# Values and denominators of a step issued between the next step's two blocks of scores

## The edit

Within a step, the call of `values` for the step before now stands ahead of the second `key_scores`. The row scores given to that second block and the third group of row scores move along with their places in the program: they now come behind the values. The other engines' programs are the same.

```diff
                 key_scores(b, j, 2 * u, (nb, 1 - j, one))
                 if u == 0 and nb is not None:
                     key_transposes(nb, 1 - j)
-                key_scores(b, j, 2 * u + 1, (nb, 1 - j, two))
                 if u:
                     values(b, u - 1)
                 elif not first:
                     values(b - 1, STEPS - 1)
+                key_scores(b, j, 2 * u + 1, (nb, 1 - j, two))
                 row_scores(nb, 1 - j, three)
                 if u == 4 and nb is not None:
                     maxima_rows(nb, 1 - j)
```

## The computation

```python
kv_r = _apply_rope(kv_c, sin_k[None], cos_k[None])
q_r = jnp.einsum('bshq,hqr->bhsr', q_big, W_qr)
k_r = jnp.einsum('bld,hdr->bhlr', kv_r, W_kr)
scores = jnp.einsum('bhsr,bhlr->bhsl', q_r, k_r)
attn = jax.nn.softmax(scores, axis=-1)
ctx_c = jnp.einsum('bhsl,bld->bhsd', attn, kv_r)
```

## Baseline

| | before |
|---|---|
| median of 3 runs | 2834.22 us (2830.03 to 2835.85) |
| profiled execution | 2836.31 us, its span 2834.5 us |
| TensorE busy, whole span | 2496.5 us (88%) |
| VectorE, ScalarE, GpSimd busy | 1638.8, 1228.7, 1437.9 us |
| exponentials, line 1053 (768) | 393.8 us, 547 ns each |
| values, line 1617 (1536) | 331.0 us |
| scores, lines 1599 and 1601 (768 each) | 300.5 and 281.1 us |
| stretch 900 to 1100 us | TensorE 192.82, VectorE 108.52, ScalarE 104.13, GpSimd 130.39 us busy; granted clock 1.00 |

### Its profile

How to read it: one execution, slowest core, us unless ns; L and a number is a source line. 1 busy time by engine, 2 the same in 40 slices (tenths; PEclk the granted TensorE clock), 3 DMA queues, 4 the chain that set the end, 5 groups by cost and what they waited for, 6 DMA issues and landing times. The chain is left out here.

```text
span 2834.5 us, 52921 instructions
## 1 busy us (share of the span) xinstructions
PE 2496.5 (88%) x16744; PEld 1647.1 (58%) x16744; DVE 1638.8 (58%) x2550; ACT 1228.7 (43%) x2370; POOL 1437.9 (51%) x1198
## 2 busy tenths in 40 slices
PE   4257999799999999999999989899888679999997
PEld 1113666455555555555555745677666568888886
DVE  3897777545555555555555233566545556566665
ACT  3112222355555555555554021344344356666644
POOL 0452555566666666666665100344255246565664
PEclk8566999799999999999999999999789679999999
DMA  3352110000000000000000200000000045555554
GB/s 72 88 136 66 32 30 26 27 15 18 17 20 23 17 17 20 23 17 17 20 23 10 71 0 0 3 0 0 1 1 0 10 127 166 149 164 152 164 161 135
DMA packets 101385, 144.64 MB, mean 51 GB/s; under 512 B 19109, under 2 KB 76021, under 8 KB 101334
## 3 DMA queue, kind: packets, MB, share of 16 engines
q1 hardware_dynamic: 101334, 143.96, 18.0%
HBM read 134.14 MB, written 2.31 MB: 48 GB/s over the span
## 5 line engine op out<-in xcount | busy, mean ns | idle before, releaser
L1053 ACT ACTIVATE b_pt<-ps 125x448 f32<-125x448 f32 x768 | 393.8, 547 | 407.6 <-PE ps L1601 387.2
L1318 POOL TENSOR_TENSOR b_sum<-b_pt 125x448 f32<-125x448 f32 x384 | 432.8, 1147 | 241.7 <-PE ps L1626 223.8
L706 DVE TENSOR_REDUCE b_mx<-ps 128x1 f32<-128x500 f32 x672 | 401.9, 669 | 226.5 <-PE ps L1585 226.5
L1617 PE MATMUL ps<-b_pt,b_kvr 125*64 125x448 f32 x1536 | 331.0, 551 | 12.9 <-ACT q_ctx L929 12.9
L1599 PE MATMUL ps<-q_all,b_khi 128*125 (+1 forms) x768 | 300.5, 391 | 28.0 <-ACT b_pt L1053 25.5
L1601 PE MATMUL ps<-b_q,b_klo 128*125 128x448 f32 x768 | 281.1, 366 | 0.0
L1417 POOL TENSOR_TENSOR e_gulo<-e_wgu,e_guhi 128x512 fp32r<-128x512 f32 x136 | 191.7, 1410 | 175.3 <-ACT e_guhi L929 173.6
L1585 PE MATMUL ps<-b_khi,b_q 96*128 96x500 f32 x672 | 255.3, 431 | 3.7 <-DVE b_klo L700 3.7
L1876 PE MATMUL ps<-e_xhi,e_guhi 128*128 (+1 forms) x544 | 202.0, 371 | 10.4 <-issue 10.4
L700 DVE TENSOR_TENSOR b_klo<-ps,b_khi 64x375 fp32r<-64x375 f32 x128 | 69.9, 546 | 235.0 <-ACT b_khi L929 233.1
L1876 PE MATMUL ps<-e_xhi,e_gulo 128*128 (+1 forms) x544 | 201.7, 371 | 0.0
(11 more groups left out here) (240 smaller groups left out, 4939.7 us busy)
## 6 DMA issues: line engine op xcount, KB each, us to landing
e_wgu<-in_W_exp SPq DMA_DIRECT2D x136, 256.0 KB, 2.8
e_tw<-route_rows SPq DMA_DIRECT2D x136, 224.0 KB, 3.4
e_wd<-in_W_exp SPq DMA_DIRECT2D x136, 128.0 KB, 2.5
b_kv<-in_ctx SPq DMA_DIRECT2D x32, 375.0 KB
m_bb<-bc_rows SPq DMA_DIRECT2D x16, 672.0 KB, 6.5
m_cc<-bc_rows SPq DMA_DIRECT2D x16, 672.0 KB, 4.6
b_rrep<-b_rec SPq DMA_DIRECT2D x256, 28.0 KB, 1.8
a_wq<-in_Wq SPq DMA_DIRECT2D x16, 128.0 KB, 2.1
```

What stands on the lines that cost most here:

```text
L706: v.tensor_reduce(b_mx3[:, j, k // 3, k % 3:k % 3 + 1], ps[:, k % 3, 0:4 * KP], AX.X, ALU.max).then_inc(b_mxd.sem, 1)
L1053: nc.scalar.activation(b_pt[:, c % 4, CHUNK * g:CHUNK * g + CHUNK], ps[0:KP, 3 + (2 * c + g) % 3, 0:CHUNK], ACT.Exp).then_inc(b_exp.sem, 1)
L1318: ins = p.tensor_tensor(b_sum[:, half], b_pt[:, 2 * u % 4, half], b_pt[:, 2 * u % 4 + 1, half], ALU.add)
L1617: ins = mm(ps[64 * g:64 * g + 64, 6, 0:CHUNK], b_kvr[:, c, :], b_pt[:, c % 4, CHUNK * g:CHUNK * g + CHUNK], start=c == 0, stop=c == KC - 1 ...
```

## Expected

It took TensorE, working in order, to bound the stage: 2.0 us (step 1) plus 1.2 us (step 4) in about 30 sequences, 96 us, less 6 us, gave 2834 + 90 = 2924 us, range 2885 to 2950.

## Timing with the edit

Change in run time: +6.3%.

The change makes the kernel slower: 3014.42 us (median of 4 runs, 3005.78 to 3015.68) against 2835.03 us, a ratio of 1.0632 with a 95% interval of 1.0608 to 1.0656. That is 179 us more.

A forecast was written before the change was run, and what follows sets the result against it.

The forecast's parts named there:

- The delay of ScalarE's chain: Step 1: q_ctx copy and values 1.3 us later, plus 0.9 us second block, less 0.2 us waits: 2.0 us per sequence.
- The sum: Steps 1 and 4 together: 3.2 us in each of about 30 sequences, 96 us.
- The wait ahead of the transposition of the maxima: End of step 4: TensorE waits for VectorE's last reductions and hand-offs, about 1.2 us per sequence.
- The row scores: Places where VectorE now catches up with row scores behind the values: 6 us taken off the total.

## Review

### Why the prediction was wrong

The forecast was slower, 2924 us (2885 to 2950), and the kernel took 3014 us: right in direction, but half the size. The main cause of the measured outcome is in steps 0 and 1 of each sequence. With values and denominators ahead of it, step 0's second block of scores comes late; ScalarE's queue behind it (exponentials, key copies, exponentials, and last the copy of the finished context) ends late; TensorE waits 3.6 us for that copy, and this wait drops TensorE's clock to half. With steps 0 and 1 put back into the old order the kernel took 2907.94 us instead of 3014.42, 106 of the 179 us.

Below, the stage span is the time from the first transposition of the row maxima to the last, 31 sequences: 977.5 us before and 1156.8 us after.

**The delay of ScalarE's chain: right.** The prediction said that the values of a new sequence start 1.3 us later, counted from the place where step 0's second block used to start. In the kernel before they started 918.30 - 911.84 = 6.46 us behind that place; after, 940.51 - 932.75 = 7.76 us: 1.3 us. It also put the second block of step 1 behind them, 2.0 us in all per sequence. Three row scores of that step, which it did not name, stand behind the values in both kernels and leave the difference as it is. Measured, it is what steps 0 and 1 cost without the clock: 112 - 46 = 66 us of stage span over 31 sequences, 2.1 us each. Here 112 is what came back with steps 0 and 1 in the old order (1156.8 - 1044.8), and 46 is the share of the clock, below. When the context was copied earlier on ScalarE, with TensorE's order untouched, the wait fell from 3.6 to 0.44 us and the kernel to 2876.33 us; part of that gain is waiting which the kernel before already had.

**The clock: left out, the step that failed.** The sum held each matmul at its old duration, and took a longer wait as costing its own length. The profile after shows values of 3.25 us instead of 1.72 behind each wait of 3.6 us, at a granted clock of 0.50 (1.2 GHz). With 16 unused matmuls put into the wait they were back at 1.72 us and the clock at 1.00, and the kernel took 2964.36 us, 50 us less; by stage span it is 1156.8 - 1110.7 = 46 us. The Trainium skill's page "TensorE: Matmul & The Clock Gate" describes in its section "HAM oscillation — how this bites in real kernels" a loop whose waits throttle the engine anew in each turn, so that each burst starts cold. The trace agrees: in the change the values behind the wait took 3.25 or 3.26 us in 30 of the 31 sequences; in the last one, where the wait was 1.29 us, they took 1.72.

**The wait ahead of the transposition of the maxima: right, 1.2 us forecast.** TensorE's matmuls idle 0.98 us there, 31.6 us over all 32 sequences. The distance of the values around it gives somewhat more, as an estimate: it grew from 4.09 us (935.62 to 939.71 in the kernel before) to 5.77 (922.17 to 927.94), and two row scores moved into it, about 0.24 us each by the kernel before, where a stretch with seven of them takes 5.78 us (929.84 to 935.62) and this one with none 4.09. That leaves 1.2 us.

**The row scores: wrong sign.** The prediction took 6 us off, as VectorE could catch up behind the values. In the middle steps there are seven row scores from one step's values to the next in both kernels, a group of three in a row and two pairs spread among score matmuls. In the kernel before, the group of three came right behind the values and denominators (it comes behind them in both kernels, but only now with a block of scores between), when VectorE had had their 2.2 us to empty the three banks. Now a pair comes first and the three behind it. VectorE takes 0.6 us each (seven in 4.19 us), and the weight loads of the row scores waited 62.7 us in all for it, against 32.4 us before. A middle step took 6.18 us; with the three put right behind the values again, as in the kernel before, it took 5.77 us. At a steady clock, with steps 0 and 1 in the old order, this brought the kernel from 2907.94 to 2874.22 us (25 us by the stage span), and those waits down to 32.5 us. So that term is some 25 us of loss instead of 6 us of gain.

By stage spans the 179 us are then: 66 of delay in steps 0 and 1, 46 of clock, about 31 ahead of the transposition, 25 of row scores, and some 11 us that no run assigned; by the estimate of 1.2 us the transposition has 37 and 5 are left. The split between the first two rests on the run with unused matmuls in the wait, whose waits elsewhere were those of the change.

**A theory that fell on the way.** From the profile after it looked as if step 1 were the place, for there the 3.6 us wait stands. With step 1 alone put back the kernel still took 2971.18 us: the wait became 2.1 us in front of step 1's last scores. Only with step 0 put back too did it go. A wait shows where the chain ends, and the change that made it can be a step earlier.

### What to carry to other kernels

Before moving work ahead of something on the busiest engine, follow what that something feeds on the other engines to the end of their queues: here a block of scores moved 2.2 us back delayed a queue of ScalarE operations (exponentials, key copies, exponentials, context copy) whose last one TensorE needed. Price a new wait on TensorE of some microseconds with the clock it may cost, not with its length alone; in this kernel 3.6 us of waiting cost another 1.5 us of slow matmuls. And an experiment that changes only a small term should be run where the clock is steady, otherwise its gain can vanish in a slow stretch that grows.

### What the runs showed of the hardware

The length of a wait alone did not decide whether the clock fell. With step 1 put back, consecutive sequences had the same waits (2.11 and 0.41 us, then 2.10 and 0.41 us), and the values after them took 2.83 us in one and 1.72 us in the next. Over the stage 17 of the 31 sequences had slow values (2.31 to 3.11 us).

Nor did the slow stretch end with a given amount of work. In the change the clock was at 0.50 for about 3.4 us, which the values filled. With the row scores spread and all steps in the changed order, it was at 0.50 for 5.5 us behind the same wait of 3.6 us, through the denominators and the next row scores. The middle steps were shorter there (5.76 us from values to values against 6.18), and yet the stage span hardly moved (1154.6 against 1156.8 us). From one sequence's transposition to the next both kernels took about 37.5 us (three sequences from 889.3 to 1002.0 us in the change, from 887.0 to 999.6 us with the row scores spread). Why the slow stretch grew by just what the steps had won, no run here tested.
